# Row broadcasts of a graph attention loop, one step at a time behind the gathers

### Which function is being tuned?

```
src, dst: 200000 edges, sorted by dst; N = 12500 nodes; D = 128; 200 relations
h = relu(layernorm(x)); rf = rel_emb[edge_type]
for l in range(2):
    xj, xi = h[src], h[dst]
    a = leaky_relu(concat([xj, rf, xi]) @ A1_w[l] + A1_b[l], 0.2)
    e = a @ A2_w[l] + A2_b[l]
    alpha = segment_softmax(e, dst, N)
    gate = sigmoid(edge_weight * G_w[l] + G_b[l])
    msg = (alpha * gate)[:, None] * ((xj @ Wv_w[l] + Wv_b[l]) * rf)
    h = relu(segment_sum(msg, dst, N) + h @ W0_w[l] + W0_b[l])
x = x + h
h = relu(layernorm(x))
out = x + relu((h + segment_sum(h[src], dst, N) / max(degree, 1)) @ W + b)
```

### What does the change do?

The buffer `row_sb` gets four slots of one group instead of two. Each broadcast carries one step (64 KB written) instead of four (256 KB). Step j of the group two ahead is issued when gather j of the present group has landed; the last two groups of a batch issue the first two of the next batch. Eight broadcasts are issued ahead of the loop. `row_tab` is longer by 16 rows, for the broadcasts that run past the last batch, which replace the one that stood behind the loop.

```
@@ plan_steps
-            sp.dma_start(C.row_tab.rearrange("(c p) w -> p c w", p=P),
+            sp.dma_start(C.row_tab[0:STEPS, :].rearrange("(c p) w -> p c w", p=P),
                          rows[:, :, :, :].rearrange("p c f e -> p c (f e)")).then_inc(rows_stored, 16)
+            sp.dma_start(C.row_tab[STEPS:STEPS + BATCH, :], rows[0:BATCH, 0, :, :].rearrange("p f e -> p (f e)")
+                         ).then_inc(rows_stored, 16)
...
-            sp.wait_ge(rows_stored, 64)
+            sp.wait_ge(rows_stored, 80)
@@ attention
-        row_sb = K.sb("row_sb", [P, 2, GROUP, 2, P], BF16)
+        row_sb = K.sb("row_sb", [P, GPB, GROUP, 2, P], BF16)
...
-        rows_in = [K.sem(f"rows_in{i}") for i in range(2)]
+        rows_in = [K.sem(f"rows_in{i}") for i in range(GPB)]
...
+            def step_rows(at, slot, j):
+
+                sp.dma_start(row_sb[:, slot, j, :, :].rearrange("p f e -> p (f e)"),
+                             over_partitions(C.row_tab[bass.ds(at, 1), :])).then_inc(rows_in[slot], 16)
...
                 if logits:
                     for g in range(GPB):
-                        waits(sp, hot_ready, k * GPB + (g - 1))
-                        sp.dma_start(row_sb[:, g % 2, :, :, :].rearrange("p s f e -> p (s f e)"),
-                                     over_partitions(C.row_tab[bass.ds(k * BATCH + g * GROUP, GROUP), :]
-                                                     .rearrange("(a s) w -> a (s w)", a=1))
-                                     ).then_inc(rows_in[g % 2], 16)
+                        for j in range(GROUP):
+                            wait_alone(sp, got_in[g * GROUP + j], k * 16 + 16, passed)
+                            if j == 0:
+                                waits(sp, hot_ready, k * GPB + (g - 1))
+                            step_rows((k * BATCH if g < GPB - AHEAD else k * BATCH + BATCH)
+                                      + (g + AHEAD) % GPB * GROUP + j, (g + AHEAD) % GPB, j)
                         if norm and g == 1:
                             sums_tables(k, 1 - par)
                 elif par == 0:
-
-                    sp.wait_ge(hot_ready, NBATCH * GPB - 1)
-                    sp.dma_start(row_sb[:, 0, :, :, :].rearrange("p s f e -> p (s f e)"),
-                                 over_partitions(C.row_tab[0:GROUP, :].rearrange("(a s) w -> a (s w)", a=1))
-                                 ).then_inc(rows_in[0], 16)
                     sums_tables(k, 1 - par)
+            for g in range(AHEAD):
+                for j in range(GROUP):
+                    step_rows(g * GROUP + j, g, j)
             run_batches(sp, emit)
...
                 if pack == 0:
-                    dve.wait_ge(rows_in[g % 2], k0 * (16 * GPB // 2) + (par * GPB // 2 + g // 2 + 1) * 16)
+                    dve.wait_ge(rows_in[g % GPB], (k0 + par) * (16 * GROUP) + (g // GPB + 1) * (16 * GROUP))
                     waits(dve, z_ready, (k0 + par) * GPB + (g - 1))
-                keys = row_sb[:, g % 2, :, pack // 3, :]
+                keys = row_sb[:, g % GPB, :, pack // 3, :]
```

More of the change, by code:

```diff
@@ L51 @@
 AW = D + 1
+AHEAD = 2
 NEG = -1.0e30
@@ L1473, in gnn @@
         C.facts_tab = dram("facts_tab", [4, STEPS + BATCH])
-        C.row_tab = dram("row_tab", [STEPS, 2 * P], BF16)
+        C.row_tab = dram("row_tab", [STEPS + BATCH, 2 * P], BF16)
         C.mask_tab = dram("mask_tab", [STEPS, 3 * P])
```

### Where does the old version spend its time?

How to read it: one execution, slowest core, us unless ns; L and a number is a source line. 1 busy time by engine, 2 the same in 40 slices (tenths; PEclk the granted TensorE clock), 3 DMA queues, 4 the chain that set the end, 5 groups by cost and what they waited for, 6 DMA issues and landing times. The chain is left out here.

```text
span 7779.0 us, 194351 instructions
## 1 busy us (share of the span) xinstructions
PE 5994.3 (77%) x46725; PEld 4981.5 (64%) x46725; DVE 5290.5 (68%) x15840; ACT 3706.7 (48%) x19399; POOL 5268.4 (68%) x5032
## 2 busy tenths in 40 slices
PE   1589999999999958999999999994355555555554
PEld 0278888888888836888888888883233333333332
DVE  3878888888888878888888888886533333333334
ACT  0367777777777735777777777773000000000002
POOL 0077777777777705777777777772477777777771
PEclk9999999999999979999999999996555555555556
DMA  5345555555555434555555555553322222222223
GB/s 125 102 140 143 142 142 143 142 143 143 141 144 142 141 109 145 143 143 142 142 142 143 142 141 144 142 142 111 98 53 53 53 53 53 53 53 53 53 53 108
DMA packets 709910, 894.58 MB, mean 115 GB/s; under 512 B 326063, under 2 KB 454999, under 8 KB 709847
## 3 DMA queue, kind: packets, MB, share of 16 engines
q0 software_dynamic: 214032, 548.99, 25.4%
q1 hardware_dynamic: 495815, 344.88, 16.4%
HBM read 824.24 MB, written 68.91 MB: 115 GB/s over the span
## 5 line engine op out<-in xcount | busy, mean ns | idle before, releaser
L927 POOL DMA_INDIRECT a_got<-source_tab,a_index x3328 | 3665.4, 1101 | 1021.9 <-issue 902.6
L964 PE MATMUL a_z_ps<-rel_tabs,a_hot 128*128 128x256 bf16 x16640 | 2370.4, 273 | 58.9 <-DVE a_hot L1068 40.2
L1330 PE MATMUL s_sum_ps<-s_got,s_sel 128*128 128x129 f32 x3328 | 1149.4, 478 | 1123.2 <-DVE s_sel L1346 909.8
L1312 POOL DMA_INDIRECT s_got<-h_tab,s_index x1664 | 1584.6, 952 | 509.9 <-issue 438.7
L1330 PEld LDWEIGHTS s_sum_ps<-s_got,s_sel 128*128 128x128 f32 x3328 | 800.3, 317 | 1472.2 <-DVE acc L1356 705.8
L964 PEld LDWEIGHTS a_z_ps<-rel_tabs,a_hot 128*128 128x128 bf16 x16640 | 1458.3, 98 | 250.3 <-issue 68.0
L1356 DVE TENSOR_TENSOR acc<-acc,s_sum_ps 128x129 f32 x1664 | 482.0, 290 | 1332.3 <-PE s_sum_ps L1330 1213.8
L1068 DVE TENSOR_SCALAR a_hot<-a_row_sb,iota_part 128x512 bf16<-128x512 bf16 x3336 | 1173.4, 353 | 115.2 <-DMA a_row_sb<-row_tab 114.2
L973 PE MATMUL a_z_ps<-a_got,ident 128*128 128x128 f32 x6656 | 1062.8, 291 | 142.4 <-DMA a_got<-source_tab,a_index 134.5
L1014 ACT ACTIVATE a_msg<-a_msg,a_wgt 128x128 f32<-128x128 f32 x3328 | 1064.5, 403 | 155.4 <-DVE a_wgt L1138 155.4
L1100 DVE SCALAR_TENSOR_TENSOR acc<-acc,a_shrink,a_sum_ps 128x129 f32 x3328 | 1109.1, 333 | 9.3 <-DVE acc L1100 2.4
(11 more groups left out here) (194 smaller groups left out, 5214.8 us busy)
## 6 DMA issues: line engine op xcount, KB each, us to landing
a_row_sb<-row_tab SPq DMA_DIRECT2D x834, 256.0 KB
a_got<-source_tab,a_index POOLq DMA_INDIRECT x3328
s_got<-h_tab,s_index POOLq DMA_INDIRECT x1664, 2.5
source_tab<-n_out SPq DMA_DIRECT2D x196, 128.0 KB, 1.7
own_tab<-n_out SPq DMA_DIRECT2D x196, 64.0 KB, 1.5
m_own<-own_tab SPq DMA_DIRECT2D x28, 448.0 KB, 3.7
a_gate<-gate_tab SPq DMA_DIRECT2D x416, 8.0 KB
skip_tab<-l_other SPq DMA_DIRECT2D x1, 6272.0 KB, 23.6
```

The lines of the kernel that those rows point to most:

```text
L927: pool.indirect_dma_start(got[:, g, j, :, :].rearrange("p f d -> p (f d)"), None, C.source_tab, bass.IndirectOffsetOnAxis(ap=index[:, par, ...
L964: pe.matmul(z_ps[g % 2][:, j, :], hot[:, g % 2, pack, j, :], C.rel_tabs[:, n, :, :].rearrange("p f d -> p (f d)"), start=(n == 0 and j % 2 ...
L1312: pool.indirect_dma_start(got[:, g, j, 0:D], None, C.h_tab, bass.IndirectOffsetOnAxis(ap=index[:, par, n:n + 1], axis=0)).then_inc(got_in[ ...
L1330: mm = pe.matmul(sum_ps[j // 2][:, j % 2, 0:AW], sel[:, g % 2, j, :], got[:, g, j, :], start=True, stop=True)
```

### What were the times without the change?

| | |
|---|---|
| median of 3 runs | 7776.48 us (7774.57 to 7780.29) |
| the profiled execution, its own time | 7780.78 us |
| its span in the trace | 7779.0 us |
| TensorE matmuls busy | 5994.3 us (77%) |
| VectorE busy | 5290.5 us (68%) |
| ScalarE busy | 3706.7 us (48%) |
| GpSimd busy | 5268.4 us (68%) |
| all DMA queues | 894.58 MB, 115 GB/s on average |

### What was predicted before the run?

GpSimd was taken to bound the attention loop: a batch goes from 22.4 us to 24.1 to 26.5 us, taken as 25.1. That is 2.7 x 208 = 560 us more, about 8340 us, range 8110 to 8640.

### Faster or slower?

The edit cost 15.2% of the run time.

The changed kernel takes 8962.23 us (median of 4 runs, 8950.58 to 8966.31), the kernel before 7777.45 us beside it: a ratio of 1.152, 95% interval 1.150 to 1.153. It is slower by 1185 us.

A forecast was written before the change was run, and what follows sets the result against it.

The forecast's parts named there:

- The cause, slower by a round trip a batch: Attention loop, SyncE: the next batch's index load waits behind broadcasts for gather 15's landing; net 1.7 to 4.1 us a batch.
- GpSimd has no slack: Attention loop: gathers fill 391.45 of 500 us, idle before each almost always 0.30 us of issue; a batch costs 22.4 us.
- The size of the round trip, 4.1 us a batch: Batch boundary: landing 1.3, block table issue 1.7, first gather 1.3, SyncE's wait 0.1, less 0.30: about 4.1 us idle GpSimd.
- The excess of the gathers, 0 to 2.4 us a batch to be won by small broadcasts: GpSimd gathers: mean 1.10 us against 0.95; small broadcasts removing all excess would leave 20.0 of 22.4 us a batch.
- The table loads as what slows a gather: Attention loop: table loads still collide with gathers, so 25.1 us a batch was taken, between 24.1 and 26.5.

### Why the prediction had the right cause and too small a sum

**The cause, slower by a round trip a batch: right.** The change made SyncE wait for each gather's landing ahead of each row broadcast. SyncE works in order, and the index load of the next batch stood behind these waits, so GpSimd sat idle at each of the 208 batches from its last gather until that gather had landed and the index had come: 7.27 us at one boundary, where it was 0.30 us before. This is the main cause of the 1185 us. With only the two index and block loads moved half a batch ahead the changed kernel took 7829.95 us, 1132 us less. With only the wait added to the kernel before, it took 8516.3 us, 733 us more.

**GpSimd has no slack: right.** In the kernel before, its usual gap of 0.30 us ahead of each of 3328 gathers makes 998 of the 1021.9 us of idle time, so it waited for anything else for some 24 us only. In each of the other five traces the gathers' busy time plus the idle time ahead of them accounts for the growth of the span to within 4 us:

| kernel | gathers busy, us | idle ahead, us | change of the sum | change of the span |
|---|---|---|---|---|
| before | 3665.4 | 1021.9 | | 7779.0 (span) |
| changed | 3471.9 | 2385.2 | +1169.8 | +1169.8 |
| wait alone added to the kernel before | 3493.8 | 1930.5 | +737.0 | +735.5 |
| changed, index ahead of the last broadcast | 3509.9 | 2158.7 | +981.3 | +983.8 |
| changed, index early | 3712.6 | 1022.1 | +47.4 | +50.4 |
| changed, no wait for landings | 3654.6 | 1026.8 | -5.9 | -9.1 |

TensorE's granted clock fell from 1.00 to 0.90 between 2000 and 2500 us, and its mean matmul with the relation tables went from 273 to 282 ns. (1.00 is the upper of the clock's two levels, 2.4 GHz; 0.90 is a mean of stretches at either.) It is a follower: the clock is 1.00 again in the kernel with the early index, and GpSimd's account closes without it.

**The size of the round trip, 4.1 us a batch: this step failed.** The idle time grew by 1363.3 / 208 = 6.55 us a batch. The sum had three parts, and two of them were too small. This table has their averages over the 206 batch boundaries inside the two layers, in us:

| | predicted | changed | changed, index ahead of the last broadcast | wait alone added to the kernel before |
|---|---|---|---|---|
| end of the batch's last gather to its landing | 1.3 | 2.62 | 2.69 | 1.82 |
| from there to the end of the block table's issue | 1.8 | 1.83 | 1.01 | 1.07 |
| from there to the next batch's first gather | 1.3 | 2.42 | 2.12 | 1.80 |
| idle GpSimd at the boundary | 4.4 | 6.87 | 5.82 | 4.69 |

The usual gap of 0.30 us is in the last row. SyncE's issue time was right. The 1.3 us for the landing matched TensorE's wait with a gather that the row doesn't name, and the 1.3 us for the tables came from the first batch, where little else was under way. With just the wait added to the kernel before, the idle time grew by 4.37 us a batch, near the predicted 4.1, but by luck: both latencies are longer there too, and no broadcast stands between the landing and the index load, which saves 0.7 us.

The change also altered the traffic. Against the wait alone, its landing comes 0.80 us later, SyncE's issue takes 0.76 us more with a broadcast in the way, and the tables take 0.62 us more; these are the 2.2 us between 6.55 and 4.37. Over all gathers whose landing is recorded, the median from issue to landing is 3.9 us in the changed kernel and 2.8 us with the wait alone. That the broadcasts which start at each landing share the DMA engines with the next gathers is the likely reason; no run here isolates it. The Trainium skill, "DMA: Bandwidth & Descriptors", section "Queues, rings and completion order", says that each DMA engine takes turns between its queues packet by packet, and 3.9 against 2.8 us agrees with that.

**What a DMA costs beside its data.** The index table is 8 KB, and from the end of the block table's issue to the gather that needs both, 1.3 to 2.4 us went by: 392.91 to 394.18 in the first batch of the kernel before, 2015.52 to 2017.30 with the wait alone, 2029.33 to 2031.76 in the changed kernel. The Trainium skill, "DMA: Bandwidth & Descriptors", section "Anatomy of one DMA", gives for a DMA that GpSimd issues a fixed cost of about 2.0 us whatever the size, most of it until the write is confirmed, and says that a wait on a semaphore is held by the issuing sequencer. The table loads are issued by SyncE and timed here from the end of their issue, so their 1.3 to 2.4 us is near that figure but no measurement of it. SyncE's held-up index load is the second statement at work.

**The excess of the gathers, 0 to 2.4 us a batch to be won by small broadcasts: failed.** The prediction took about 1.4 us; 193.5 / 208 = 0.93 us went away, and not by the broadcasts. With the small broadcasts and no wait for landings the gather's mean was 1098 ns (1101 before); with the large ones and the wait it was 1050 ns. The mean fell in the three kernels in which GpSimd stands idle at each batch (1043 to 1055 ns, from 1101) and not in the two others (1098 and 1116 ns); no run shows why. Together the two misses make the difference between 2.7 us a batch and 6.55 - 0.93 = 5.62 us.

**The table loads as what slows a gather: wrong for the slowest ones.** Some gathers take 1.8 us or more, 150 in the kernel before. All 150 overlap the issue of a table load, and 148 overlap both of VectorE's scans, so the trace of the kernel before can't tell the two apart. Other runs do. With the wait alone added there are 60 such gathers: 58 overlap both scans, and no table load is issued during any of them or in the 1.5 us before. With the small broadcasts and no wait for landings there are 196: 193 overlap both scans, 3 a table load.

### What carries over to other kernels?

A wait put into an in-order issuing engine is a wait for everything behind it in that program: list what follows up to the next use by the engine without slack, above all prefetches, and issue those ahead of the wait. Where a prefetch becomes a dependent load, count the whole loop (landing, issue, landing) once for each iteration, and take the landings from a trace with the traffic that the change makes, since they grew here from 2.8 to 3.9 us. Removing a visible wait is worth next to nothing while another engine is saturated: with small broadcasts and no wait for landings, VectorE's idle time ahead of the one-hots fell from 115 to 0.1 us, and the kernel took 11 us less.

### What did the runs show of the hardware?

An indirect gather on GpSimd takes 0.95 us or, at a given place of VectorE's work, about twice that. Timeline of the kernel before:

```profile
2026.76 0.41 DVE L1158 TENSOR_TENSOR_SCAN a_before<-a_mask,a_logit 16x128 f32<-16x128 f32 x1
2026.84 2.06 POOL L927 DMA_INDIRECT a_got<-source_tab,a_index  x1 [0.30 <-issue]
2027.10 0.39 DVE L1160 TENSOR_TENSOR_SCAN a_after<-a_mask,a_logit 16x128 f32<-16x128 f32 x1
2027.41 0.65 DVE L1080 TENSOR_TENSOR a_sel<-iota_free,a_dstc 128x512 f32<-128x512 f32 x1
2028.00 0.33 DVE L1100 SCALAR_TENSOR_TENSOR acc<-acc,a_shrink,a_sum_ps 128x129 f32 x1
```

SyncE issues table loads meanwhile, at 2027.10 for one. In the kernel before with the wait alone added, it issues nothing from 2053 to 2058 us:

```profile
2054.78 0.41 DVE L1160 TENSOR_TENSOR_SCAN a_before<-a_mask,a_logit 16x128 f32<-16x128 f32 x1
2055.05 1.87 POOL L929 DMA_INDIRECT a_got<-source_tab,a_index  x1 [0.30 <-issue]
2055.12 0.39 DVE L1162 TENSOR_TENSOR_SCAN a_after<-a_mask,a_logit 16x128 f32<-16x128 f32 x1
2055.43 0.65 DVE L1082 TENSOR_TENSOR a_sel<-iota_free,a_dstc 128x512 f32<-128x512 f32 x1
```

Both gathers begin while a scan runs and go on through three VectorE instructions with two inputs in SBUF, without a gap, to 0.9 to 1.1 us more than 0.95. The Trainium skill, "SBUF — State Buffer", section "Who interferes with whom", says that VectorE and GpSimd share one pair of SBUF ports under an exclusive lock, and that `tensor_tensor` with both inputs in SBUF contends with GpSimd's reads. The slow gathers agree with it, but others do not. This one of the kernel before holds a `tensor_tensor` of the same shape, both inputs in SBUF, and isn't slowed:

```profile
2019.09 0.95 POOL L927 DMA_INDIRECT a_got<-source_tab,a_index  x1 [0.30 <-issue]
2019.31 0.69 DVE L1107 TENSOR_TENSOR a_bent<-a_bent,a_sign 128x512 f32<-128x512 f32 x1 [0.17 <-ACT a_bent L1048]
```

In that trace this instruction, on `a_bent`, lies wholly inside 181 gathers, all of 0.94 or 0.95 us, and the comparison that makes `a_sel` wholly inside 363, of 1.48 to 2.07 us. So two inputs in SBUF alone don't slow a gather. What does stays open, as no run took the scans or the comparison away.

The excess over 0.95 us, 3665.4 - 3328 x 0.95 = 504 us in the kernel before, all on the engine without slack, is what a next change could look at. The 150 gathers of over 1.8 us hold some 160 us of it; most of the rest is in 1,128 gathers of 0.97 to 1.8 us.
